# Summing the edge rows of two mean sweeps in 128 runs, one per partition, with VectorE

### What does this kernel compute?

```python
def _mean_aggregate(h, src, dst, num_nodes):
    msgs = h[src]                                   # 106250 x 128, float32
    summed = segment_sum(msgs, dst, num_segments=num_nodes)
    deg = segment_sum(ones(src.shape[0]), dst, num_segments=num_nodes)
    return summed / maximum(deg, 1.0)[:, None]

neigh = _mean_aggregate(x, src, dst, n)
h = relu(x @ W_in[0] + neigh @ W_in[1])
neigh = _mean_aggregate(h, src, dst, n)
h = h @ W_out[0] + neigh @ W_out[1]
...
x = _layernorm(x + h)
```

### What was edited?

The padded edges are cut into 128 runs of 832 (`T`) consecutive edges, one run for each partition. Gather `t` brings row `t` of all 128 runs, and VectorE adds the row before it, in place, where `dst` goes on: `row[t] += goes_on[t] * row[t - 1]`, with one factor for each partition. There are four slots of eight rows; each full slot is stored in `scan_rows` with one DMA of 512 KB. TensorE, ScalarE and PSUM have no part in the steps of the sweep.

A segment that crosses from one run into the next needs the sum of the run before. Once per sweep, after the last store, GpSimd gathers from `scan_rows` the last row of each run's leading segment; TensorE turns the last rows of the runs, VectorE scans the carries over the 128 runs, TensorE turns them back, VectorE adds them to the gathered rows, and GpSimd scatters these back. Then the node gathers begin, with indices that follow the plain order of the rows (`end_row`). The marks `goes_on`, the leading segments' ends and the indices of the senders by run are made once, at the start of the first sweep, from `src` and `dst`.

The diff, cut; in `mean_phase` the lines of before, which stand above, are left out.

```diff
@@ -38,7 +38,9 @@
...
 RING = 8
...
-assert NB % (2 * STRETCH) == 0 and STRETCH * CT * 4 == P
+TR = 2 * CT
+RUNS = T // TR
+assert RUNS % SLOTS == 0 and T % TR == 0 and NB % (2 * STRETCH) == 0 and STRETCH * CT * 4 == P
...
@@ -130,6 +132,7 @@
...
+        end_row = sb("end_row", [P, NT], I32)
...
@@ -602,6 +605,7 @@
...
+                    chain(v.tensor_copy(end_row[:, :], end_f[:, :]))
...
@@ -685,7 +689,19 @@
...
-        marks = [over_head[:, :].bitcast(BF16)[:, h * RING * EB:(h + 1) * RING * EB] for h in range(2)]
+        run_rows = [gath_flat[:, s * TR * F:(s + 1) * TR * F].rearrange("p (c f) -> p c f", f=F) for s in range(SLOTS)]
+        src_run, dst_run = over_head[:, 0:T].bitcast(I32), over_head[:, T:2 * T].bitcast(I32)
+        goes_on, goes_in = over_head[:, 2 * T:3 * T], over_head[:, T:2 * T]
+        dst_flat, flat_zero = over_head[:, 3 * T:4 * T], gath_flat[:, RING * CT * (F + HEADS):RING * CT * (F + HEADS) + T]
...
+        lead_rows, carries = prod[0][:, 0:F], prod[1][:, 0:P + 1]
...
+        lead_in, lead_out = rank_in
...
@@ -728,7 +744,7 @@
...
                 def gather(q, s):
                     g = 2 * q + s
-                    if g == 0 or g - 1 in checked:
+                    if k <= 3 and (g == 0 or g - 1 in checked):
...
@@ -744,7 +760,7 @@
                     for c in range(GROUP_TILES[g]):
...
                         pool.indirect_dma_start(out=ring[g % len(ring)][:, c, 0:width], out_offset=None, in_=from_d[:, :],
-                                                in_offset=bass.IndirectOffsetOnAxis(ap=end_i[:, t:t + 1], axis=0)).then_inc(node_got[g], 16)
+                                                in_offset=bass.IndirectOffsetOnAxis(ap=(end_i if k <= 3 else end_row)[:, t:t + 1], axis=0)).then_inc(node_got[g], 16)
...
@@ -765,7 +781,7 @@
                     for c in range(TC):
                         pool.indirect_dma_start(out=first_scores[:, c, :] if k == 2 else firsts[c // CT][:, c % CT, :], out_offset=None, in_=(score_d if k == 2 else recv_d)[:, :],
...
-                if gathers:
+                if 1 <= k <= 3:
...
@@ -1305,103 +1321,120 @@
         def mean_phase(k):
...
+            m = started["mean"]
+            summed_before = (T - 1) * m
+            gathered_before, stored_before = 16 * CT * (NB // RING) * (1 + m), 16 * (RUNS // SLOTS) * m
+            def run_row(t):
+                return run_rows[t // TR % SLOTS][:, t % TR, :]
+            by_run = scan_d[:, :].rearrange("(p t) f -> p t f", p=P)
             def gpsimd(pool):
...
+                if m == 0:
+                    pool.memset(src_run[:, :], 0).then_inc(run_filled, 1)
+                    pool.memset(dst_run[:, :], N).then_inc(run_filled, 1)
+                    pool.memset(before_run[:, :], -1).then_inc(run_filled, 1)
+                    pool.iota(run_start[:, :], pattern=[[0, 1]], base=0, channel_multiplier=T).then_inc(run_filled, 1)
+                    pool.wait_ge(run_loaded, 16 * 5)
+                for t in range(T):
+                    j = t // TR
+                    if t % TR == 0 and j >= SLOTS:
+                        pool.wait_ge(e_scan, summed_before + (j - SLOTS + 1) * TR)
+                        pool.wait_ge(stored[j % SLOTS], stored_before + 16 * (j // SLOTS))
+                    pool.indirect_dma_start(out=run_row(t), out_offset=None, in_=send_d[:, :],
+                                            in_offset=bass.IndirectOffsetOnAxis(ap=src_run[:, t:t + 1], axis=0)).then_inc(gathered[t // CT % RING], 16)
+                for s in range(SLOTS):
+                    pool.wait_ge(stored[s], stored_before + 16 * (RUNS // SLOTS))
+                pool.indirect_dma_start(out=lead_rows[:, :], out_offset=None, in_=scan_d[:, :],
+                                        in_offset=bass.IndirectOffsetOnAxis(ap=lead_end[:, :], axis=0)).then_inc(lead_in, 16)
+                pool.wait_ge(lead_summed, m + 1)
+                pool.indirect_dma_start(out=scan_d[:, :], out_offset=bass.IndirectOffsetOnAxis(ap=lead_end[:, :], axis=0),
+                                        in_=lead_rows[:, :], in_offset=None).then_inc(lead_out, 16)
+                pool.wait_ge(lead_out, 16 * (m + 1))
             def sync(sp):
...
+                if m == 0:
+                    sp.wait_ge(run_filled, 4)
+                    full = E // T
+                    for t, name in ((src_run, "src"), (dst_run, "dst")):
+                        sp.dma_start(t[0:full, :], a[name][0:full * T].rearrange("(p t) -> p t", t=T)).then_inc(run_loaded, 16)
+                        sp.dma_start(t[full:full + 1, 0:E - full * T], a[name][full * T:E].rearrange("(p t) -> p t", p=1)).then_inc(run_loaded, 16)
+                    with nc.allow_non_contiguous_dma("one word of each run"):
+                        sp.dma_start(before_run[1:P, :], a["dst"][0:(P - 1) * T].rearrange("(p t) -> p t", t=T)[:, T - 1:T]).then_inc(run_loaded, 16)
+                for j in range(RUNS):
+                    sp.wait_ge(e_scan, summed_before + (j + 1) * TR - 1)
+                    sp.dma_start(by_run[:, j * TR:(j + 1) * TR, :], run_rows[j % SLOTS]).then_inc(stored[j % SLOTS], 16)
             def tensor(pe):
...
+                if m == 0:
+                    pe.wait_ge(whole_ready, 1)
+                    pe.matmul(bank[2][:, 0:P], whole_all[:, :], ident[:, :], start=True, stop=True).then_inc(whole_turned, 1)
+                pe.wait_ge(e_scan, summed_before + T - 1)
+                pe.transpose(bank[0][:, 0:P], run_row(T - 1), ident[:, :]).then_inc(last_turned, 1)
+                pe.wait_ge(carries_made, m + 1)
+                pe.transpose(bank[1][:, 0:P], carries[:, 0:P], ident[:, :]).then_inc(carries_turned, 1)
             def scalar(act):
...
+                pass
             def vector(v):
...
+                def chain(ins):
+                    ins.then_inc(v_done, 1)
+                    v.wait_ge(v_done, 1)
+                    v.sem_inc(v_done, -1)
+                if m == 0:
+                    v.wait_ge(run_loaded, 16 * 5)
+                    v.memset(flat_zero[:, :], 0.0).then_inc(v_done, 1)
+                    v.memset(carries[:, 0:1], 0.0).then_inc(v_done, 1)
+                    v.tensor_copy(before_f[:, :], before_run[:, :]).then_inc(v_done, 1)
+                    v.tensor_copy(start_run[:, :], run_start[:, :]).then_inc(v_done, 1)
+                    v.tensor_copy(dst_flat[:, :], dst_run[:, :]).then_inc(v_done, 1)
+                    v.wait_ge(v_done, 5)
+                    v.sem_inc(v_done, -5)
+                    v.tensor_tensor(goes_on[:, 1:T], dst_flat[:, 1:T], dst_flat[:, 0:T - 1], ALU.is_equal).then_inc(v_done, 1)
+                    v.tensor_tensor(goes_on[:, 0:1], dst_flat[:, 0:1], before_f[:, :], ALU.is_equal).then_inc(v_done, 1)
+                    v.wait_ge(v_done, 2)
+                    v.sem_inc(v_done, -2)
+                    chain(v.tensor_copy(goes_in[:, :], goes_on[:, :]))
+                    chain(v.memset(goes_in[:, 0:1], 1.0))
+                    chain(v.tensor_tensor_scan(dst_flat[:, :], goes_in[:, :], flat_zero[:, :], 1.0, ALU.mult, ALU.add))
+                    chain(v.reduce_sum(lead_len[:, :], dst_flat[:, :], mybir.AxisListType.X))
+                    v.tensor_tensor(start_run[:, :], start_run[:, :], lead_len[:, :], ALU.add).then_inc(v_done, 1)
+                    v.tensor_scalar(lead_len[:, :], lead_len[:, :], float(T), None, ALU.is_equal).then_inc(v_done, 1)
+                    v.wait_ge(v_done, 2)
+                    v.sem_inc(v_done, -2)
+                    chain(v.tensor_scalar(start_run[:, :], start_run[:, :], -1.0, None, ALU.add))
+                    chain(v.tensor_copy(lead_end[:, :], start_run[:, :]))
+                    chain(v.tensor_tensor(lead_len[:, :], lead_len[:, :], goes_on[:, 0:1], ALU.mult))
+                    v.tensor_copy(whole_all[:, :], lead_len[:, 0:1].to_broadcast([P, P])).then_inc(whole_ready, 1)
+                    v.wait_ge(whole_turned, 1)
+                    chain(v.tensor_copy(whole_row[:, :], bank[2][:, 0:P]))
+                for t in range(T):
+                    if t % CT == 0:
+                        v.wait_ge(gathered[t // CT % RING], gathered_before + 16 * CT * (t // (CT * RING) + 1))
+                    if t > 1:
+                        v.wait_ge(e_scan, summed_before + t - 1)
+                    if t > 0:
+                        v.scalar_tensor_tensor(run_row(t), run_row(t - 1), goes_on[:, t:t + 1], run_row(t), ALU.mult, ALU.add).then_inc(e_scan, 1)
+                v.wait_ge(e_scan, summed_before + T - 1)
+                v.wait_ge(last_turned, m + 1)
+                v.tensor_tensor_scan(carries[:, 1:P + 1], whole_row[:, :], bank[0][:, 0:P], 0.0, ALU.mult, ALU.add).then_inc(carries_made, 1)
+                v.wait_ge(lead_in, 16 * (m + 1))
+                v.wait_ge(carries_turned, m + 1)
+                v.scalar_tensor_tensor(lead_rows[:, :], bank[1][:, 0:P], goes_on[:, 0:1], lead_rows[:, :], ALU.mult, ALU.add).then_inc(lead_summed, 1)
```

(20 more changed lines are left out.)

### What does the profiler show before the change?

One profiled execution on the slowest core, in us unless ns is written; L12 is line 12 of the kernel. 1 busy time (PEld: TensorE's weight loads), 2 busy tenths in 40 slices (PEclk: granted clock), 3 DMA queues, 4 the chain that ended last, 5 costly groups with the idle time before them and its releaser, 6 DMA issues. The chain is left out here.

```text
span 5695.5 us, 75749 instructions
## 1 busy us (share of the span) xinstructions
PE 3101.5 (54%) x16319; PEld 2303.2 (40%) x16319; DVE 2305.7 (40%) x4133; ACT 1225.4 (22%) x2253; POOL 3646.7 (64%) x3810
## 2 busy tenths in 40 slices
PE   1258888888488885355555543433333533334335
PEld 0245555554366664344444432333333323333333
DVE  3324444444467663455555563222222222222224
ACT  0012222222144442222222221111111211111111
POOL 2277777776701105777777765777777767777776
PEclk7579989999799997677777775555555655555557
DMA  9969999998289994333434333444444334444443
GB/s 256 305 194 301 296 296 307 304 299 286 72 299 323 322 312 103 92 108 106 110 105 110 104 104 111 128 135 127 134 129 133 113 124 136 127 134 128 135 134 95
DMA packets 701308, 1015.77 MB, mean 178 GB/s; under 512 B 151345, under 2 KB 403178, under 8 KB 691146
## 3 DMA queue, kind: packets, MB, share of 16 engines
q1 hardware_dynamic: 379672, 485.85, 26.0%
q0 software_dynamic: 134688, 301.60, 20.3%
q10 hardware_dynamic: 186780, 226.46, 11.5%
HBM read 580.89 MB, written 433.03 MB: 178 GB/s over the span
## 5 line engine op out<-in xcount | busy, mean ns | idle before, releaser
L1321 POOL DMA_INDIRECT gath<-sender_table,src_cols x1664 | 1573.7, 946 | 575.2 <-issue 504.3
L1404 DVE TENSOR_TENSOR_SCAN scan<-over_head,scan,bank 128x512 f32<-128x512 bf16 x416 | 532.4, 1280 | 1567.8 <-PE bank L1371 1538.9
L1361 PE MATMUL bank<-ident,gath 128*128 128x128 f32 x1664 | 464.0, 434 | 1281.5 <-DMA gath<-sender_table,src_cols 1281.5
L1594 POOL DMA_INDIRECT gath<-attention_table,src_cols x832 | 811.0, 975 | 263.0 <-issue 190.6
L1118 POOL DMA_INDIRECT gath<-joint_table,src_cols x832 | 791.8, 952 | 259.1 <-issue 191.5
L1361 PEld LDWEIGHTS bank<-ident,gath 128*128 128x128 f32 x1664 | 297.7, 217 | 1447.5 <-DMA gath<-sender_table,src_cols 1447.5
L1387 ACT ACTIVATE rows<-bank 128x512 f32<-128x512 f32 x416 | 248.4, 597 | 1854.5 <-PE bank L1371 1854.5
L746 POOL DMA_INDIRECT gath<-scan_rows,end_i x147 | 141.7, 964 | 572.8 <-ACTq L1521 528.8
L1371 PE MATMUL bank<-ident,scan 128*128 128x128 f32 x1664 | 440.1, 420 | 1.0 <-DVE scan L1404 1.0
L1293 DVE TENSOR_TENSOR_SCAN scan<-meta,scan,bank 128x512 f32<-128x512 bf16 x208 | 266.2, 1280 | 362.4 <-DVEq L1290 360.6
L1371 PEld LDWEIGHTS bank<-ident,scan 128*128 128x128 f32 x1664 | 361.0, 230 | 1.8 <-DVE scan L1404 1.8
(11 more groups left out here) (250 smaller groups left out, 5005.5 us busy)
## 6 DMA issues: line engine op xcount, KB each, us to landing
scan_rows<-rows SPq DMA_DIRECT2D x624, 256.0 KB
recv<-receiver_rows SPq DMA_DIRECT2D x416, 256.0 KB
attention_scan_rows<-rows ACTq DMA_DIRECT2D x208, 264.0 KB
receiver_rows<-gath ACTq DMA_DIRECT2D x26, 2048.0 KB, 11.7
factor_rows<-gath ACTq DMA_DIRECT2D x208, 256.0 KB
scan_rows<-rows ACTq DMA_DIRECT2D x208, 256.0 KB
gath<-factor_rows SPq DMA_DIRECT2D x208, 256.0 KB
over_head<-edge_meta SPq DMA_DIRECT2D x52, 1024.0 KB
```

What stands on the lines that cost most here:

```text
L1321: pool.indirect_dma_start(out=gath[s][:, c, 0:F], out_offset=None, in_=table[:, :], in_offset=bass.IndirectOffsetOnAxis(ap=src_cols[:, t:t ...
L1361: ins = pe.transpose(b[:, c * P:(c + 1) * P], gath[s][:, c, 0:F], ident[:, :])
L1404: v.tensor_tensor_scan(scan[i % 2][:, :], go_on, pre_ps[i % 2][:, :], scan[1 - i % 2][:, EB - 1:EB], ALU.mult, ALU.add).then_inc(e_scan, 1)
L1594: pool.indirect_dma_start(out=gath[s][:, c, :], out_offset=None, in_=att_d[:, :], in_offset=bass.IndirectOffsetOnAxis(ap=src_cols[:, t:t + ...
```

### How fast was the old version?

| | before |
|---|---|
| time, median of three | 5707.53 us |
| profiled execution: time, span | 5697.47 us, 5695.5 us |
| mean granted TensorE clock | 0.708 |
| first mean sweep (first to last sender gather) | about 3454 to 4494 us |
| second mean sweep | about 4570 to 5610 us |
| busy in the whole span | PE 54%, VectorE 40%, ScalarE 22%, GpSimd 64% |
| busy in the first sweep, of 1040 us | PE 405.8, VectorE 264.9, ScalarE 122.4, GpSimd 786.5 us |

### What was predicted before the run?

GpSimd's issue of the sender-row gathers was taken to bound both mean sweeps. The terms summed as 5707.5 + 27 (sweep ends) + 6 (setup) + 8 (interference) = 5749 us, 8 times in 10 between 5733 and 5780 us.

### Faster or slower?

The kernel now needs 1.2% more time.

The changed kernel takes 5778.22 us (median of six runs, 5765.39 to 5789.53), the kernel before 5709.97 us beside it. The ratio is 1.0119, with a 95% interval of 1.0105 to 1.0134: 68 us slower.

The account below looks back on a forecast made before the run.

Parts of the forecast that it names:

- the serial ends of the two sweeps: Between last sender gather and first node gather: landing, sums, store and leading rows add 13.3 us per sweep, 27 for both.
- the setup ahead of the first: Ahead of the first mean sweep: the fills and five loads cost about 6 us.
- interference: In both mean sweeps: VectorE's sums on SBUF operands slow gathers, 8 us in all, up to 40 if phases lock.
- The bound by GpSimd's gathers: Both mean sweeps: one gather starts every 1.249 us, 832 per sweep take 1040 us, and no time comes back.
- The other side: Mean sweeps: gather cadence shrinks 3% as TensorE and ScalarE fall silent, 62 us back, about 5687 us; faster by over 0.2%: 3%.

### Why was the prediction right, and which term was wrong?

The prediction gave 5749 us, with a range of 5733 to 5780: to the 5707.5 us of the kernel before it added 27 us for the serial ends of the two sweeps, 6 for the setup ahead of the first and 8 for interference, 41 in all. Measured were 5778.22 us, 68 us above the kernel before beside it (ratio 1.0119, 1.0105 to 1.0134). The side and the mechanism were right. The range held by 1.8 us, and in part by luck: its upper end allowed for an interference of up to 40 us, which did not come, and the 31 us that did come were in the setup. That term was mis-sized six times over, and it is the largest part of the slowdown.

**Main cause: the setup ahead of the first mean sweep, 37.3 us of the 68.** The prediction put the fills and the five loads that GpSimd waits for at about 6 us, with no row behind the figure and no regard to the shape of the loads. In the trace the first sender gather waited 35.6 us for the last load to land. Two of the loads, of `src` and `dst`, go to 127 partitions, and while they ran the DMA engines were 6% busy and moved 26 GB/s: one engine of sixteen, 3,328 bytes every 0.125 us. With these two loads issued as 112 and 15 partitions the stretch took 7.4 us, and the kernel 5747.16 us beside 5778.22 us for the changed kernel on the same chip. With the loads of the last, partial run left out the stretch stayed at 37.1 us, so it is the two loads of 127 partitions that cost the time. They have 127 partitions since the edges fill 127 runs and a part of one. One engine for 127 partitions is the behaviour which the Trainium skill describes in "DMA: Bandwidth & Descriptors", section "Why a DMA increments its semaphore by 16 and not by 1": a DMA uses the largest number of engines up to 16 that divides both sides' slowest dimension, and 127 partitions give one. The trace agrees, with 6.4% of sixteen engines for 127 partitions, and a mean of 51.4% over the 5.9 us of the loads after the split.

**The bound by GpSimd's gathers: right.** The prediction said that 832 gathers at 1.249 us set each sweep whatever the other engines do, and that nothing comes back. TensorE's 406 us and ScalarE's 122 us of busy time in a sweep fell to 0.8 and 0, VectorE's rose from 265 to 300, and the sweep went from 1039.3 to 1043.3 us (the second to 1040.9). Before the change TensorE had ended only 2.4 us of GpSimd's idle time.

**The serial end of a sweep: right, 11.9 us each against 13.3 forecast.** Where the node gathers used to follow the last sender gather after 1.26 us, they now follow after 13.13. With the carries left out 7.5 us remained, so 5.6 us are the gather, addition and scatter of the leading rows, and the 7.5, 6.2 more than the old 1.26, are the wait until the last rows have landed, are summed and are stored. The terms were near: landing 2.5 us (2.6 forecast), sums 1.5 (1.8), store 3.4 (3.4), leading rows 2.6 (2.7), the addition and the wake-ups 0.6 (1.1), scatter 2.5 (3). One sum took 0.35 us, where the row that the forecast went by had 0.29, but four follow each other every 0.38 us and not every 0.44. The old kernel hid all of this, since its first node gathers waited only for the blocks they needed.

**Interference of the sums with the gathers: right in kind, and small.** Forecast were 8 us for both sweeps. With the sums left out the sweeps were 5.5 and 3.7 us shorter, 9.2 in all, and no gather of the second sweep took over 0.961 us, where 26 had taken over 1.0, each of them started while a sum ran. Against the kernel before only 5.7 us show: with the sums left out the sweeps are 3.5 us below it, the usual gather taking 944 ns in place of 947, for a reason that was not tried. The Trainium skill, "SBUF — State Buffer", section "Who interferes with whom", says that a VectorE instruction with two SBUF inputs contends with a GpSimd instruction that reads SBUF. These runs agree: both inputs of a sum and the indices of a gather lie in SBUF, and the sums hold up gathers. But a held gather lost at most 0.13 us in the second sweep (1.071 against 0.944), less than half of a sum's 0.354 us.

**The other side.** The strongest way to a faster kernel was a cadence 3% shorter once TensorE and ScalarE fall silent, worth 62 us. With the sums left out as well it became 0.1 to 0.2% shorter (1037.3 against 1039.3 us for 832 gathers).

The terms with their sizes in the trace (setup 37.3, the two sweep ends 23.8, the sweeps 5.7, the node stretch 0.7) add up to 67.5 us for the measured 68. With 37.3 in place of 6 the forecast would have been 72 us of slowdown, 4 too many.

### What carries over to other kernels?

Where one engine's issue of gathers sets the pace, removing other engines' work gained nothing, and every step put on that engine's chain between two phases cost its full latency, here 12 us for each sweep. Before adding a load that something waits for, look at its number of partitions: 127 has no divisor up to 16 but 1, and the load fell to a single DMA engine; with it issued as 112 + 15 partitions the setup took 7.4 us in place of 37.3. When a queue shows a long issue, ask what stands ahead of it: leaving out the DMA that showed 15.65 us gained nothing.

### What was not expected of the hardware?

A load of 127 partitions of 3,328 bytes moved at 26 GB/s while it ran, one packet each 0.125 us, where the same bytes as 112 + 15 partitions moved with the other loads at a mean of 144 GB/s over 5.9 us. DMAs behind such a load took 6.5 and 15.7 us to issue, and 0.23 to 0.43 us once it was split.

No cost of TensorE's clock stands out. Before the change the granted clock of a mean sweep was already 0.50, that is 1.2 GHz, with TensorE busy for 406 of 1040 us. After it TensorE is idle through the sweep at the same 0.50. In the node stretch the first dense products took 2.04 and 1.70 us in place of 1.10 and 1.02, later ones 1.02 again. The stretch took 76.2 us in place of 75.5, but 75.0 to 76.8 in the other profiled executions after the change, so the 0.7 us cannot be put down to the clock.
